# Fourteen rounds of two sequences: from a hardware loop to written-out code

**Profile.** How to read it: one execution, slowest core, us unless ns; L and a number is a source line. 1 busy time by engine, 2 the same in 40 slices (tenths; PEclk the granted TensorE clock), 3 DMA queues, 4 the chain that set the end, 5 groups by cost and what they waited for, 6 DMA issues and landing times.

```text
span 2526.6 us, 66590 instructions
## 1 busy us (share of the span) xinstructions
PE 2301.6 (91%) x17506; PEld 1452.8 (57%) x17506; DVE 2022.2 (80%) x5459; ACT 2242.8 (89%) x6757; POOL 1748.9 (69%) x1803
## 2 busy tenths in 40 slices
PE   3899899998989999899998999989899998999997
PEld 2565565565656555566555565556566555666555
DVE  6789787888878888788887877978788887888974
ACT  3899899898989989899898998989899898999995
POOL 3777677776667767677676776767677676777773
PEclk9999999999999999999999999999999999999998
DMA  5222222222222222222232322222222223232220
GB/s 141 66 53 68 60 68 68 61 57 63 68 65 63 62 60 60 68 68 64 50 72 60 71 60 60 62 64 64 68 68 54 68 60 69 63 68 57 66 65 14
DMA packets 85298, 161.98 MB, mean 64 GB/s; under 512 B 21440, under 2 KB 47936, under 8 KB 84896
## 3 DMA queue, kind: packets, MB, share of 16 engines
q1 hardware_dynamic: 84896, 157.30, 27.0%
HBM read 14.61 MB, written 4.19 MB: 7 GB/s over the span
## 4 chain that ended last, share of the span: by engine, by line
PE 48%; ACT 18%; issue 14%; DVE 14%; POOL 1%; DVEq 1%; ACTq 1%; POOLq 0%
PE p_sum L440 10%; PE p_alt L440 9%; PE p_pt L468 5%; PE p_pt L457 5%; PE p_misc L483 3%; DVE merged L1030 3%; PE p_qk L408 3%; ACT cs L697 2%; DVE probs L1067 2%; PE p_qk L409 2%; ACT hT L703 2%; DVE prod_q L1019 2%; PE p_sum L448 2%; ACT later L710 2%; DVE neg_max L1038 2%
## 5 line engine op out<-in xcount | busy, mean ns | idle before, releaser
L1374 POOL TENSOR_SCALAR scaled<-exp,recip,wslot 128x128 f32<-128x128 f32 (+1 forms) x1024 | 504.7, 502 | 681.1 <-DVE recip L1046 681.1
L1356 POOL TENSOR_TENSOR prod_k<-k_sb,pair_cs 128x1024 f32<-128x1024 f32 x256 | 605.3, 2365 | 19.6 <-ACT k_sb L739 19.3
L1038 DVE TENSOR_REDUCE neg_max<-merged 128x4 f32<-128x1024 f32 (+1 forms) x512 | 474.1, 942 | 2.2
L440 PE MATMUL p_sum<-rot 64*128 64x256 f32 (+1 forms) x2048 | 426.1, 495 | 0.0
L440 PE MATMUL p_alt<-rot 64*128 64x512 f32 (+1 forms) x2048 | 417.2, 486 | 0.0
L1365 POOL TENSOR_TENSOR rot<-prod_q 128x512 f32<-128x512 f32 x256 | 325.9, 1273 | 25.9 <-DVE prod_q L1019 20.2
L1019 DVE TENSOR_TENSOR prod_q<-p_qk,pair_cs 128x1024 f32<-128x1024 f32 x256 | 311.3, 1216 | 36.9 <-PE p_qk L409 33.7
L1365 POOL TENSOR_TENSOR rot<-prod_k 128x512 f32<-128x512 f32 x256 | 325.7, 1272 | 18.7
L468 PE MATMUL p_pt<-probsT,v_sb 128*64 128x256 f32 (+1 forms) x2048 | 228.4, 345 | 118.8 <-ACT probsT L734 90.9
L457 PE MATMUL p_pt<-cst,probs 128*128 128x128 f32 x1536 | 271.0, 286 | 42.1 <-DVE probs L1067 28.4
L734 ACT ACTIVATE probsT<-p_pt 128x384 f32<-128x384 f32 x512 | 246.9, 482 | 68.4 <-PE p_pt L457 67.5
(11 more groups left out here) (155 smaller groups left out, 5015.7 us busy)
## 6 DMA issues: line engine op xcount, KB each, us to landing
pair_cs<-cs SPq DMA_DIRECT2D x1024, 128.0 KB, 2.3
code_pair<-code SPq DMA_DIRECT2D x512, 8.0 KB
x_ln<-in_L_attn_x_dram SPq DMA_DIRECT2D x32, 128.0 KB, 2.2
x_out<-in_L_attn_x_dram SPq DMA_DIRECT2D x32, 128.0 KB, 2.1
out_dram<-x_out SPq DMA_DIRECT2D x32, 128.0 KB, 2.2
wq_sb<-in_L_attn_wq_dram SPq DMA_DIRECT2D x1, 512.0 KB, 3.6
wo_sb<-in_L_attn_wo_dram SPq DMA_DIRECT2D x1, 512.0 KB, 4.4
cst<-shape_constants SPq DMA_DIRECT2D x1, 384.0 KB, 3.5
```

Of the source, the lines that this page charges most:

```text
L440: mm(to, q, key, start=(factor is code_pair), stop=False)
L1038: nc.vector.tensor_reduce(neg_max[:, m, to], merged[:, m, cols].rearrange("p (a j) -> p a j", a=4), AX.X, ALU.max, negate=True).then_inc(m ...
L1356: tt(prod_k[:, :, :].rearrange("p c (s i) -> p c s i", s=2), k_sb[:, kv % 2].rearrange("p c (o i) -> p c o i", o=1).broadcast_to([128, 2, ...
L1374: ts(scaled[:, r, cols], exp0[:, r, cols], recip0[:, r, n:n + 1], wslot[:, par, n, g, 0:1], ALU.mult, ALU.mult).then_inc(scaled_made, 1)
```

**Starting point.**

| | before |
|---|---|
| measured times | 2527.05 us (2525.53 to 2529.64) |
| profiled execution: its time, its span | 2528.39 us, 2526.6 us |
| instructions in the span | 66,590 |
| TensorE matmul busy | 2301.6 us (91%) |
| ScalarE busy | 2242.8 us (89%) |
| VectorE busy | 2022.2 us (80%) |
| GpSimd busy | 1748.9 us (69%) |
| granted TensorE clock, mean | 0.985 of full speed |

**Task.**

```python
def attn(x, wq, wk, wv, wr, wo):             # B, N = 32, 256; H = 16, KV = 4, D = 64
    q, k, v = ...                            # projections; k and v repeated 4 times
    logits = (x @ wr).reshape(B, N, H, K_NODES).transpose(0, 2, 1, 3)
    tk_vals, tk_idx = jax.lax.top_k(logits, TOP_K)
    tk_w = jax.nn.softmax(tk_vals, axis=-1)
    member = jax.nn.one_hot(tk_idx, K_NODES).sum(axis=-2) > 0
    pos = jnp.cumsum(m_i, axis=2) - m_i
    for n in range(K_NODES):
        c, s = cos_c[pos[..., n]], sin_c[pos[..., n]]
        qr = q * c + _rotate_half(q) * s
        kr = k * c + _rotate_half(k) * s
        scores = jnp.einsum('bhid,bhjd->bhij', qr, kr) * SCALE
        scores = jnp.where(causal[None, None] & mk, scores, NEG)
        outs.append(jnp.einsum('bhij,bhjd->bhid', softmax(scores), v))
    y = (tk_w[..., None] * gathered).sum(axis=3)
    return y.transpose(0, 2, 1, 3).reshape(B, N, H * D) @ wo
def ffn(x, Win, bin_, W1, b1, W2, b2, Wout, bout):
    s = jnp.einsum('btd,dm->btm', x, Win) + bin_
    h = jax.nn.relu(s[..., None] * W1 + b1)
    g = jnp.einsum('btmh,mh->btm', h, W2) + b2
    return jnp.einsum('btm,md->btd', g, Wout) + bout
xn = _layernorm(x)
out = x + attn(xn, ...) + ffn(xn, ...)
```

**Change tried.** The `Fori` loop becomes a Python loop, so the fourteen rounds are written out for all five engines. The sequence number is now a Python integer in them: waits compare with constants and addresses are constants. The helpers `wait` and `first` take their integer branches; for sequences 1 and 2 some waits then have a value of zero or less and are not emitted, and in `transpose_x` a wait on `v_made` is emitted where nb is the integer 1 or 2, as it was before. Otherwise order, buffers and operations are as they were.

```diff
             prologue()
             steps(0, 0, True, True)
-            with eng.Fori(0, (B - 4) // 2) as i:
+            for i in range((B - 4) // 2):
                 steps(i * 2 + 1, 1, True, True)
                 steps(i * 2 + 2, 0, True, True)
             steps(B - 3, 1, True, True)
```

**Outcome.** Change in run time: -3.0%.

The kernel took 2451.19 us (2449.9 to 2451.94, four runs) against 2526.88 us before: ratio 0.9699, 95% interval 0.9682 to 0.9715, or 75.7 us less. The profiled execution took 2449.9 us.

What follows compares the result with a forecast made beforehand. The prediction took a chain through TensorE (91% busy in the loop), ScalarE and VectorE as the bound. Whole jumps plus a small part of the register work would save about 67 us, giving 2460 us, range 2448 to 2476.

Steps and rivals of the forecast that it cites:

- Jumps on the path: Loop's jumps back: VectorE and TensorE gaps lie on the chain once per round; a jump costs 4.64 us net, thirteen 60.3.
- a VectorE gap of 3.07 us: VectorE idling for "issue" before one routing operation, 13 times, at most 3.0 us; on the chain, in series with TensorE's gap.
- a TensorE gap of 2.08 us: TensorE idling before a value product, 13 times, at most 2.4 us; on the chain, in series with VectorE's gap.
- a net price of 4.64 us: Output projection in one round: pitch 79.12 us with a jump against 74.48 without, so each jump costs 4.64 us.
- 60.3 us from the one round: Loop's thirteen jumps, priced at 4.64 us each from a single round, cost 60.3 us.
- 65.5 us from the whole loop: The 28 pitches from sequence 1 to 29: 2150.91 us, against 2085.4 at 74.48 each, 65.5 us less.
- its 67 us: Expected gain in the loop: the jumps go whole and a small part of the register work, about 67 us.
- Register work, "a small part" of 0.42 us a sequence: Register work ahead of waits, partly on the chain: loop pitch 0.42 us above written-out sequences; a small part would go.
- 77.2 us for that case: If all 28 loop sequences ran at the written-out end's pitch of 74.06 us, 77.2 us would go.
- No stalls in code that runs once: Slower-side rival: never-run code stalls 5.15 us in each of 28 sequences, about 2594 us; slower by over 0.2%, chance 0.03.
- the same stream: Instruction fetch: 4.69 MB for 66,590 executed, some 70 bytes each; written-out code should find the same stream.

**Why the prediction was right, and where it was short.**

The forecast was 2460 us, in a range of 2448 to 2476; the measured time is 2451.2 us.

**The main cause.** The kernel gained because thirteen jumps back over a whole round went, on VectorE, TensorE and ScalarE. With the loop put back on these three alone, and GpSimd and SyncE written out, the kernel took 2525.2 us, as the old one did (ratio 0.9996). With one jump in place of thirteen and all register work kept, it took 2463.5 us. So the step from thirteen jumps to one is worth 63.4 us of the 75.7, and the last jump with the register work 12.3 us. About 5 of the 63.4 us are register work that came cheaper with the longer body. By the pitches of the old kernel, 79.5 us on average with a jump and 74.49 without, the thirteen jumps are some 65 us, 5.0 us each, and the register work about 12 us.

**Jumps on the path, at about 5 us each: held, by a mechanism that was only partly seen.** The forecast read a VectorE gap of 3.07 us and a TensorE gap of 2.08 us once a round, one behind the other in the chain, and a net price of 4.64 us. The gaps' sum of 5.15 us is close to the measured 5.0 by luck. With the loop on one engine alone the excess was 34.6 us for VectorE, 26.4 for TensorE and 27.1 for ScalarE. Where the clock held, a jump of one engine alone cost 1.8, 1.7 and 1.6 us of the pitch, and a dip of the clock some 1.6 us more. The gaps are not simply in series, and the forecast did not name ScalarE's, since in the old trace it fell together with VectorE's. Nor did it name the clock: around a jump TensorE worked less (16.63 of 21 us against 19.36 at the same place of a sequence written out), and then the granted clock fell to 1.2 GHz for a moment, 15 times in the old loop and not at all in the new code. TensorE's busy time fell by 22.9 us with the same matmuls, so nearly a third of the gain came as clock, if that time is paid in full.

**Price of a jump taken from one round: low.** 4.64 us came from one round. Over the whole loop a jump cost 5.0 us; in two rounds the clock fell twice, and the pitch with the jump was 81.0 and 81.3 us. The forecast had both figures for the jumps, 60.3 us from the one round and 65.5 us from the whole loop, and its 67 us does not say on which it stands.

**Register work, "a small part" of 0.42 us a sequence: this term was mis-sized.** The whole of the difference went: all 28 sequences run at 74.07 us, the pitch that the written-out end already showed, and not at 74.4. The forecast had worked out 77.2 us for that case and set it aside; 76.8 us went. With all register work and one jump the kernel took 12.3 us more than written out, about 7 of which are register work. With the loop on one engine alone, the pitch without a jump rose by 0.18 us on VectorE, 0.15 on ScalarE and not at all on TensorE, so it is the waits and addresses of the first two that lie on the path; with the loop on all three it rose by the full 0.42 us. The row to trust was the stretch of the old kernel that was already in the new form.

**No stalls in code that runs once: held.** New code comes in ahead of the engines: pitches keep to 74.06 to 74.20 us through the 28 sequences. The forecast said that no more instructions would have to be fetched, which held, and expected the same stream, where it was off: 4.69 MB before became 3.77 MB after, and per instruction 70 bytes became 64. At 64 bytes the 7,627 instructions that went are 0.49 MB, by estimate; the other 0.43 MB the loop had fetched on balance without running it.

**Why the jump costs: it waits for instructions that lie far back.** Thirteen short jumps on every engine, over a single wait, left the time at 2451.0 us and the instruction traffic as it was, so a jump as such costs nothing that can be measured. In the old loop the first instruction after the jump came 3.1 to 3.5 us later on VectorE, whose round is 687 recorded instructions, and 2.7 us later on ScalarE (725), but 0.27 to 0.31 us later on GpSimd (270) and 0.29 to 0.34 us on SyncE (162). With seven rounds in the body the same two engines jumped over 1,866 and 1,098 instructions, and it took 2.87 and 2.74 us. The traffic fits: for TensorE, thirteen jumps against one, with the same register work, fetched 21 packets of 16.4 KB more, and with loops kept on GpSimd and SyncE too, whose rounds are short, 31 packets of 8.2 KB fewer came in than with the two written out. So the price goes with how far back the target lies, and is a wait for instructions. The Trainium skill, page "Runtime: NRT & Kernel Launch", section "Instruction fetch mechanics", says the same: instructions stream in ahead in order, and a taken branch to a target outside the small window that is held makes the engine wait for a fetch. By that rule the traces agree, with 3.1 to 3.5 us for the wait on VectorE. Between 270 instructions, which did not stall, and 687, which did, no body was tried.

**Why the clock falls: an association.** The dips come behind jumps that leave TensorE idle, seldom when one engine jumps (1 to 4 in a run) and about once a round when three do (14 dips). Written out, with or without short jumps, the loop has none. No run changed the clock alone.

**What to carry to other kernels.**

Where a chain shows an "issue" gap as many times as a loop jumps back, subtract the pitch without a jump from the pitch with one, over the whole run. All of it came back here when the loop was written out, and the register work with it; the written-out end of the same kernel gave the pitch to expect. Writing out pays on the engines whose round is long. GpSimd and SyncE could probably have kept their loops: with the other three in the loop theirs cost nothing, but a kernel with only these two in it was not run. Half measures work, since seven rounds per body already gave 63 of the 76 us. Price a regular stall together with what it does to TensorE's clock behind it, by comparing busy time for the same instructions.

**What the runs showed of the hardware beyond the expected.**

- A taken jump as such is free here: 13 on each engine over one wait, 2451.0 us against 2451.2.
- The distance decides. GpSimd went on 0.27 us after a jump over 270 instructions and 2.87 us after one over 1,866; SyncE 0.29 us over 162 and 2.74 us over 1,098; VectorE 3.1 to 3.5 us over 687.
- A jump back over a long round fetches more: on TensorE 21 packets of 16.4 KB for twelve jumps, about 1.75 each. The written-out kernel, whose code is some fourteen times as long in that part, moves 0.92 MB less of instructions.
- With the loop on TensorE alone, a clock dip cost 1.56 us between two sequences that both hold a jump (77.34 and 75.78 us), and 1.66 us on average over the loop, where the pitches with a jump alone range from 75.4 to 76.1 us.
- The costs of the loop on three engines do not add up: 34.6, 26.4 and 27.1 us alone, 74.0 us together. By TensorE's busy time some 21 us are lost to overlap and 7 us added by the clock, if busy time is paid in full.
